# An image classifier's tower on one core: the router's steps first, rectification shared otherwise, one layer turned, and fillers moved

### What is the reference?

```python
h = tokens(x); h = concat(cls, h)                       # (32, 65, 64)
h = h + attention(layernorm(h))                         # 8 heads
# first ffn: 8 dense experts, weighed for each of the 65 positions
feat = mean(x, axis=0); w = softmax(feat @ Wr + br)     # router, (65, 8)
h1 = relu(bn(einsum('bfd,edh->bfeh', x, W1) + b1))
h2 = relu(bn(einsum('bfeh,ehk->bfek', h1, W2) + b2))
y  = einsum('bfeh,ehd->bfed', h2, Wo) + bo
h = h + einsum('bfed,fe->bfd', y, w)
# second mixer: state-space convolution, its kernel from 1/(g - lambda) at 65 roots
h = h + causal_conv(u, K) + D * u
# second ffn: top-1 of 8 experts, capacity 1.25 T / 8
pos = (cumsum(one_hot) * one_hot).sum(-1) - 1
buf[idx, pos] = x; y = (relu(buf @ w1 + b1) @ w2 + b2)[idx, pos] * prob
h = h + y
```

### What was edited?

In the units each matmul waits for the half that it reads instead of for both. VectorE keeps the rectification of one half for units 0 and 1 alone. The router's steps stand ahead of unit work in every engine's program, and the state-space kernel's arithmetic and window rows behind it. The last group's third layer yields tokens on the partitions, with the output bias summed in. The set-up for the expert queue, the denominators and two reciprocals move. Fillers go at the start, and others come before and in the experts.

```diff
# ScalarE: relu1 waits by halves; relu2 takes both halves from unit 2 on
-                if k >= 2:
-                    sc.wait_ge(l2_done, 2 * (k - 1))
                 for r in range(2):
+                    if k >= 2:
+                        sc.wait_ge(l2_done, 2 * (k - 2) + r + 1)
...
-                for r in range(1 if k < SHARED else 2):
+                for r in range(1 if k in ON_VECTOR else 2):
...
+            sc.activation(g_inv, g_winv, ACT.Square, bias=wl[:, 1:2]).then_inc(g_sq, 1)
+            sc.wait_ge(r_done, 1)
+            sc.activation(rr[0:D, :, :], ...
...
             relu1(3)
-            relu2(2)
             turned(1, 3)
+            bent_by_scalar(2, 0)
             sc.wait_ge(rt_max, 1)
             sc.activation(rt[:, 8:16], bank(5, NE, L, D), ACT.Exp, ...
+            bent_by_scalar(2, 1)
...
             relu1(6)
+            mixed(0)
             relu2(5)
             relu1(7)
-            mixed(0)
             relu2(6)
+            mixed(1)
             relu2(7)
-            mixed(1)
+            mixed(2)
             normed3(0)
-            mixed(2)
             normed3(1)
-            mixed(3)
             normed3(2)
# VectorE
+            ve.wait_ge(g_sq, 1)
+            ve.tensor_scalar(g_inv, g_inv, wl[:, 2:3], None, ALU.add).then_inc(g_den, 1)
             ve.wait_ge(pos_done, 1)
...
             var(0, 1)
-            ve.wait_ge(g_sq, 1)
-            ve.tensor_scalar(g_inv, g_inv, wl[:, 2:3], None, ALU.add).then_inc(g_den, 1)
+            recips(2)
             scale(0, 1)
...
-                if p in RECIP:
+                if p in RECIP[2:]:
                     recips(1)
...
             bent(0)
+            attended(3)
+            mean(1, 3)
+            var(1, 3)
             ve.wait_ge(c2_done, 1)
             bend(c2[:, :], 1).then_inc(c2_mid, 1)
             at_roots(1)
-            attended(3)
-            mean(1, 3)
-            var(1, 3)
-            at_roots(2)
             scale(1, 3)
             bent(1)
-            windows_row()
+            at_roots(2)
...
-            bent(2)
             ve.wait_ge(lg_done, 1)
             ve.tensor_reduce(rt[:, 0:1], bank(5, NE, L, D), X, ALU.max, negate=True).then_inc(rt_max, 1)
+            windows_row()
...
             weigh(0)
             weigh(1)
-            bent(4)
-            output_bias()
+            first_weighed()
             weigh(2)
             first_fed()
             weigh(3)
             weigh(4)
+            output_bias()
+            weigh(5)
             fed(0)
-            weigh(5)
+            weigh(6)
             shift3(0)
-            weigh(6)
+            weigh(7)
             fed(1)
-            weigh(7)
+            first_windows()
             shift3(1)
-            first_windows()
+            fed(2)
+            fed(3)
+            shift3(2)
+            first_convolved()
+            scale(2, 3)
             ve.memset(onebf[:, :], 1.0).then_inc(set_v, 1)
...
-            fed(2)
-            first_convolved()
-            shift3(2)
-            fed(3)
-            scale(2, 3)
...
                 choice(s)
-                if s:
-                    share(1)
+                share(s)
                 places(s)
                 if s == 0:
-                    share(0)
                     shift(1)
# TensorE
-            keep_warm(4, 9)
+            keep_warm(4, 4)
             pe.wait_ge(wp_in, 16)
...
             turn_tokens(1)
-            keep_warm(1, 4)
             prepare(0, 0)
...
             def layer3(k):
+                if k == 2 * G - 2:
+                    pe.matmul(bank(5, GP * D)..., wtd[:, 0, :], bof broadcast, start=True, stop=False)
                 for q in range(2):
+                    pe.wait_ge(wm_ok, 2 * k + q + 1)
+                    if g < G - 1:
+                        m = pe.matmul(ps[D * q:D * q + D, 4 + g % 2, :], wof[:, 2 * s + q, :], h2[k][q], ...)
+                    else:
+                        for j in range(GP):
+                            m = pe.matmul(bank(5, D, 128, D * j), h2[k][q][:, 128 * j:128 * j + 128],
+                                          wof[:, 2 * s + q, :], start=False, stop=(s == 1 and q == 1 and j == GP - 1))
...
             layer1(3)
+            pe.wait_ge(o_add, G)
+            turn_norm(1, 3)
+            features(range(PAIRS - GP, PAIRS)).then_inc(ft_done, 1)
             layer2(2)
+            pe.wait_ge(ft_ok, 2)
+            pe.matmul(bank(5, NE, L, D), feat[:, :], wra[:, :], start=True, stop=True).then_inc(lg_done, 1)
             pe.wait_ge(at_ok, 1)
             ...
             layer1(4)
             pe.wait_ge(w_ok, 1)
             ...                       # router weights turned and spread
+            layer2(3)
             layer1(5)
+            layer3(0)
             layer2(4)
-            layer3(0)
...
-            turn_mixed(G - 1)
-            pe.wait_ge(y3_cp, G)
-            keep_warm(4, 5)
+            pe.wait_ge(y3_cp, G - 1)
+            keep_warm(4, 4)
+            pe.wait_ge(y_add, G)
+            keep_warm(4, 6)
...
             pe.wait_ge(ic_ok, 1)
+            pe.wait_ge(sc_mid, 16)
+            keep_warm(7, 6)
             pe.wait_ge(sc_near, 16)
-            keep_warm(0, 6)
+            keep_warm(7, 3)
+            pe.wait_ge(sc_out, 16 * (PAIRS - 1))
+            keep_warm(7, 3)
...
             for e in range(NE + 2):
                 if e < NE:
                     turn_slots(e)
+                if e in (1, 2):
+                    keep_warm(7, 1)
...
-RECIP = (0, 2, 3, 5, 6, 7, 8, 9)
-SHARED = 5
+RECIP = (0, 1, 2, 3, 4, 5, 6, 7)
+ON_VECTOR = (0, 1)
```

More of the change, by code:

```diff
@@ L254, in build @@
         cc_done, ic_ok = sem("cc_done"), sem("ic_ok")
-        z_out, sc_near, sc_out, xe_one = sem("z_out"), sem("sc_near"), sem("sc_out"), sem("xe_one")
+        z_out, sc_mid, sc_near, sc_out, xe_one = (sem(n) for n in ("z_out", "sc_mid", "sc_near", "sc_out", "xe_one"))
         xb_in = [sem(f"xb_in{i}") for i in range(len(XCH))]
@@ L297, in turn_bank, with by_vector @@
             return (0, 2, 6, 7)[g] if kind == 1 else 0
+        def by_vector(k):
+            return sum(j <= k for j in ON_VECTOR)
         def by_scalar(k):
-            return 2 * (k + 1) - min(k + 1, SHARED)
+            return 2 * (k + 1) - by_vector(k)
         def key_bank(g, k):
@@ L357, in _ @@
             sp.wait_ge(sc_near, 16)
-            sp.wait_ge(sc_out, 16 * PAIRS)
+            sp.wait_ge(sc_mid, 16)
+            sp.wait_ge(sc_out, 16 * (PAIRS - 1))
             for q, (e0, n) in enumerate(XCH):
@@ L468, in _ @@
                                       in_=up[:, c + 1, :], in_offset=None, bounds_check=NE * SL - 1,
-                                      oob_is_err=False).then_inc(sc_near if c == PAIRS - 3 else sc_out, 16)
+                                      oob_is_err=False).then_inc({PAIRS - 5: sc_mid, PAIRS - 3: sc_near}.get(c, sc_out), 16)
             po.wait_ge(ic_ok, 1)
@@ L550, in relu1, with bent_by_scalar @@
                                   scale=bna[:, 0, a:a + 1]).then_inc(r1_ok, 1)
-            def relu2(k):
-                for r in range(1 if k < SHARED else 2):
[L554 to L557, removed]
+            def bent_by_scalar(k, r):
+                a = 2 * (k % 2) + r
+                sc.wait_ge(l2_done, 2 * k + r + 1)
+                sc.activation(h2[k][r], bank(2 + r), ACT.Relu, bias=bna[:, 3, a:a + 1],
+                              scale=bna[:, 2, a:a + 1]).then_inc(r2_ok, 1)
+            def relu2(k):
+                for r in range(1 if k in ON_VECTOR else 2):
+                    bent_by_scalar(k, r)
             def mixed(g):
@@ L567, in _ @@
             sc.activation(gg[:, :], lsb, ACT.Exp, scale=-1.0).then_inc(g_exp, 1)
-            sc.wait_ge(r_done, 1)
-            sc.activation(rr[0:D, :, :], bank(6, NPOS, D).unsqueeze(1).broadcast_to([D, 2, NPOS]), ACT.Relu).then_inc(r_cp, 1)
             sc.wait_ge(g_lam, 3)
@@ L572, in _ @@
             sc.activation(g_inv, g_winv, ACT.Square, bias=wl[:, 1:2]).then_inc(g_sq, 1)
+            sc.wait_ge(r_done, 1)
+            sc.activation(rr[0:D, :, :], bank(6, NPOS, D).unsqueeze(1).broadcast_to([D, 2, NPOS]), ACT.Relu).then_inc(r_cp, 1)
             embedded(0)
@@ L987, in _, with first_weighed @@
             ve.tensor_copy(wtd[:, 1, :], bank(5, 1, NE, 128 + D).broadcast_to([NE, 128])).then_inc(wtt_cp, 1)
-            bent(3)
             ve.wait_ge(wb_done, 1)
             ve.tensor_copy(wb[:, :, :], bank(7, EP * L).rearrange("p (a l) -> p a l", a=EP)).then_inc(wb_cp, 1)
[L991 to L995, removed]
+            ve.wait_ge(wb_cp, 1)
+            def first_weighed():
+                ve.tensor_copy(bow[:, :], bank(7, D, 128, EP * L)).then_inc(wb_cp, 1)
+                ve.wait_ge(c2_mid, 1)
+                ve.tensor_tensor(c2w[:, :, :], c2[:, :].unsqueeze(2).broadcast_to([128, EP, 128]),
+                                 wb[:, :, D:L].broadcast_to([128, EP, 128]), ALU.mult).then_inc(c2_ok, 1)
             def weigh(k):
@@ L1001, in weigh @@
```

(74 more changed lines are left out.)

### Where does the old version spend its time?

The page is one execution under the profiler, slowest core; times in us unless marked ns, Lnnn a source line. Parts: engine busy times, 40 slices in busy tenths (PEclk is TensorE's granted clock), DMA queues, the critical chain, the costliest instruction groups (busy, mean ns, idle before and its releaser), DMA issues.

```text
span 251.2 us, 4667 instructions
## 1 busy us (share of the span) xinstructions
PE 183.7 (73%) x1766; PEld 117.8 (47%) x1766; DVE 154.5 (62%) x499; ACT 94.6 (38%) x180; POOL 100.1 (40%) x113
## 2 busy tenths in 40 slices
PE   4998669898898977898897777998400789828800
PEld 3865224453435654443333357987300558615700
DVE  4469435999999889794883872167610018735840
ACT  2331564626667436776566350026400032111000
POOL 5023302464566745233000424022677402770772
PEclk9999999999999999999999997555555599975555
DMA  6999000000000110002699400040011170000000
GB/s 210 386 431 361 30 3 0 0 3 0 4 0 4 45 52 3 0 0 46 123 219 201 129 0 3 3 86 4 32 53 44 25 219 1 5 17 6 16 19 13
DMA packets 12092, 17.54 MB, mean 70 GB/s; under 512 B 7847, under 2 KB 10572, under 8 KB 11366
## 3 DMA queue, kind: packets, MB, share of 16 engines
q1 hardware_dynamic: 10407, 15.51, 20.6%
q0 software_dynamic: 1376, 1.48, 2.1%
q10 hardware_dynamic: 288, 0.27, 0.4%
HBM read 12.87 MB, written 4.75 MB: 70 GB/s over the span
## 4 chain that ended last, share of the span: by engine, by line
PE 39%; issue 19%; POOL 15%; DVE 13%; ACT 6%; DMA 4%; another core or an unknown queue 1%; POOLq 1%; SPq 0%; DVEq 0%; ACTq 0%
PE ps L1594 5%; PE ps L1235 5%; PE ps L1248 4%; POOL expert_slots L467 4%; PE ps L1669 3%; POOL out L480 3%; POOL lrs L390 2%; PE ps L1679 2%; POOL rx L397 2%; PE ps L1413 2%; DMA rv<-expert_slots 2%; PE ps L1400 2%; PE ps L1620 2%; PE ps L1276 1%; PE ps L1294 1%
## 5 line engine op out<-in xcount | busy, mean ns | idle before, releaser
L1235 PE MATMUL ps<-c_sb 128*128 128x256 f32 x66 | 20.2, 468 | 19.2 <-DMA expert_slots<-rx,ixs 15.7
L480 POOL DMA_INDIRECT out<-rv x24 | 23.0, 959 | 25.7 <-DVE rv L1217 19.3
L397 POOL TENSOR_TENSOR rx<-rxt,rc 128x512 f32<-128x512 f32 x16 | 17.2, 1077 | 35.8 <-DVE rc L849 35.8
L390 POOL TENSOR_TENSOR lrs<-lvs,expo 128x4 f32<-128x4 f32 (+1 forms) x12 | 14.4, 1199 | 30.8 <-DVE lvs L698 30.8
L1235 PEld LDWEIGHTS ps<-c_sb 128*128 128x128 f32 x66 | 15.1, 238 | 21.9 <-issue 15.8
L1224 DVE TENSOR_SCALAR rz<-ps 128x336 f32<-128x336 f32 x8 | 4.0, 502 | 26.6 <-PE ps L1669 26.6
L467 POOL DMA_INDIRECT expert_slots<-rx,ixs x16 | 15.8, 987 | 9.6 <-issue 9.6
L1669 PE MATMUL ps<-rz,rx 65*128 65x336 f32 x32 | 14.5, 560 | 6.6 <-issue 3.9
L666 ACT COPY rz<-ps 64x336 f32<-64x336 f32 x8 | 3.4, 432 | 41.2 <-PE ps L1661 35.2
L838 DVE TENSOR_REDUCE mx<-ps 128x8 f32<-128x512 f32 x16 | 10.8, 677 | 7.5 <-PE ps L1362 7.3
L1679 PEld LDWEIGHTS ps<-rxt,rz 128*112 128x112 f32 x96 | 13.9, 226 | 1.9 <-issue 0.9
(11 more groups left out here) (268 smaller groups left out, 417.9 us busy)
## 6 DMA issues: line engine op xcount, KB each, us to landing
rx<-in_x SPq DMA_DIRECT2D x3, 1536.0 KB, 13.6
rxt<-kernel_windows SPq DMA_DIRECT2D x2, 1024.0 KB, 10.0
rxt<-in_x SPq DMA_DIRECT2D x1, 1536.0 KB, 20.4
expert_slots<-rxt SPq DMA_DIRECT2D x8, 170.6 KB, 16.8
kernel_windows<-kx SPq DMA_DIRECT2D x1, 1024.0 KB, 8.6
rv<-expert_slots SPq DMA_DIRECT2D x3, 341.2 KB, 4.9
rx<-in_w SPq DMA_DIRECT2D x1, 520.0 KB
rz<-in_qkvu SPq DMA_DIRECT2D x1, 518.0 KB, 10.3
```

What stands on the lines that cost most here:

```text
L390: po.tensor_tensor(lrs[:, v, 0], lvs[:, v, 0], expo[:, 0:wide(g)], ALU.pow).then_inc(ln_pow, 1)
L397: po.tensor_tensor(pp[p % 2].rearrange("p (h j) -> p h j", h=NH), sx[p % 3].rearrange("p (h j) -> p h j", h=NH), rc[:, p % 3].unsqueeze(2) ...
L480: po.indirect_dma_start(out=tokens_out, out_offset=bass.IndirectOffsetOnAxis(ap=row, axis=0), in_=xb[0:SP, k, D:2 * D], in_offset=None, bo ...
L1235: pe.matmul(bank(b, 256), ident, c128[:, 0:256], start=True, stop=True)
```

### What were the times without the change?

| what | value |
|---|---|
| median of 3 runs | 254.74 us (253.33 to 256.96) |
| profiled execution, its span | 253.29 us, 251.2 us |
| TensorE busy | 183.7 us (73%) |
| VectorE busy | 154.5 us (62%) |
| ScalarE busy | 94.6 us (38%) |
| GpSimd busy | 100.1 us (40%) |
| mean granted TensorE clock | 0.848 of full speed |

### What was expected?

No single engine was taken to bound the whole kernel; four stages each had another limit. Terms 1.2 + 1.5 + 3 + 0.3 + 2.2 = 8.2 us off 254.7 us gave 246.5 us, range 239.5 to 252.

### What happened to the run time?

New time over old: 0.972, so faster.

The changed kernel takes 246.07 us (median of 10 runs, 245.30 to 251.17); the kernel before, on the same chip, 255.69 us (10 runs, 252.21 to 258.12). The ratio is 0.972 (95% interval 0.966 to 0.978): faster by over 2%. The medians hold every execution; the ratio leaves out those in which TensorE was granted clearly less clock than in the others.

A forecast was written before the change was run, and what follows sets the result against it.

The forecast's parts named there:

- The start, 1.2 us: Before the first group's transposes: removing four fillers of 1.89 us, ahead of which the transposes stood waiting, saves 1.2 us.
- A reciprocal out of the attention loop, 1.5 us: Attention loop: of two reciprocals of 1.77 us moved out, only the one not in an idle stretch counts, 1.5 us.
- The loop that VectorE bounds: Attention loop: VectorE was taken as its limit, so moving one reciprocal out was to save 1.5 us.
- Router and units, 3 us at the convolution's start: Between attention and convolution: the router can lead by up to 4 us; 3 us counted at the convolution's start.
- falls as before: Convolution: TensorE's clock was expected to fall as in the kernel before; no saving was counted.
- The experts' router, 0.3 us: Router of the experts: saves 0.3 us, with the scatter of 16 tiles staying as it is.
- The experts' gap, 2.2 us: Experts' output scatter: a 6.12 us gap nearly all goes if fillers hold TensorE's clock, left open; 2.2 us counted.
- strongest way to slower: Fewer start fillers drop attention's clock early, ScalarE limits the units, the experts' gap grows: 261 us; slower given 0.03.

### Why was the prediction right, and where its terms were not?

The forecast was 246.5 us, with 8.2 us off 254.7; measured were 246.07 us, a ratio of 0.972, and 7.1 us between the two profiled spans. **The gain has three main causes of like size: the fillers at the start no longer stand in front of ready work (2.4 us, shown by putting them back: 248.29 us for 246.07), the units and the router are rearranged (the convolution starts 2.36 us sooner after the first row maximum), and fuller fillers before the convolution keep its clock whole for 2 us longer (1.7 us).** The number came out by luck, for the errors cancelled. By the four stretches that add up to the 7.1 us, the forecast had 1.2 us to the first row maximum where 2.81 were measured, 4.5 from there to the convolution's start where 2.36 were, nothing in the convolution where 1.73 were, and 2.5 behind it where 0.20 were.

- *The start, 1.2 us.* Right mechanism, too small. The forecast looked at the four fillers before the first group's turn, 1.89 us, and counted 1.2 of them; the turn's operand was ready at 22.21 us and the turn ran at 23.84, so they cost 1.6. The five that also went ahead of the first embedding were left out of the sum; with them the embedding started at 12.02 us for 14.04, and the first row maximum at 27.76 for 30.57. With all nine back in the changed kernel it was at 30.16.
- *A reciprocal out of the attention loop, 1.5 us.* Wrong. From the first row maximum to the end of attention took 71.04 us before (30.57 to 101.61) and 70.89 after (27.76 to 98.65). VectorE was busy 61.25 us of that before and 56.79 after: 4.5 us of its work left the loop, and the loop became 0.15 us shorter. "The loop that VectorE bounds" was the failed step; a busy share of 86% is not a bound.
- *Router and units, 3 us at the convolution's start.* Nearly right, 2.36 us, but not by the path given. The forecast took its room from the wait between the last group's addition (109.16 us) and its turn (115.50). That wait only went from 6.34 to 5.20 us (104.29 to 109.49). More came from the addition itself, which VectorE's order had held back: it runs 76.53 us after the row maximum for 78.59. The weights came 2.97 us sooner (87.85 us after the row maximum for 90.82). The clock then fell to 1.2 GHz for 3.4 us right behind them and took 1.6 us back: an execution with only the convolution's fillers as before, in which it did not fall there, started the convolution 29.82 us after the weights instead of 31.40. With the old order put back the convolution started 0.66 us later than in the changed kernel, and 2.23 us later than in the execution without the fall. With the new order alone in the kernel before no gain could be measured (251.64 to 258.41 us). The waits by halves, the shares of rectification, the turned third layer and VectorE's moved work brought the other 1.70 us together; which of them did is not shown.
- *The convolution's clock "falls as before".* Wrong: this term was missing. It fell 4.1 us after the start for 2.0, and the convolution took 10.49 us for 12.22. With the old five fillers it took 12.4 us again and the kernel 248.27 us (246.59 to 251.36). In all eight profiled executions five fillers go with 12.2 to 12.4 us and ten with 10.5 to 11.3.
- *The experts' router, 0.3 us.* About right. From the convolution's last addition to the first scatter into the slots it takes 12.31 us for 12.72, and 0.30 us of that is lost again before the first scatter out, with fillers now also between the experts (14.04 us after the last scatter into the slots for 13.74).
- *The experts' gap, 2.2 us.* Wrong as a mechanism. The 6.12 us gap in the output scatter was put down to TensorE's falling clock. The clock was whole in the experts until 222.5 us before and until 216.0 us after, and the gap stayed at 5.93 us. Its beginning lies ahead of the fall, and TensorE was busy for only 2.37 of the 5 us before 215; so the fall may follow from the gap rather than make it. What the fillers do is another thing. With the experts' old fillers put back the clock rose for only 3.4 us in the profiled execution, and three of four executions took 249.78 to 250.89 us. Over all kernels 13 of 32 executions with the old fillers ran at a mean clock of 0.81 or less, those of the kernel before at 255.70 to 258.80 us, and none of 36 with the new ones. The medians, 9.6 us apart where the profiled spans are 7.1 apart, agree with this; the ratio leaves it out.

The forecast's strongest way to slower, an early fall of the clock in attention for want of fillers, did not happen: the clock was whole through attention in the profiled execution, and in the four of the changed kernel with one part put back. It fell there for 3.4 us, at 36.0 us, in two of the three with the start of the kernel before. Putting the nine fillers back into the changed kernel did not bring that fall about; what does, no run tells.

### What carries over to other kernels?

A filler costs the time from when the work behind it is ready to its own end; nine fillers of 4.0 us cost 2.4 us here. Compare the end of the fillers with the time at which the next operand lands, and keep only those that end before. Where it pays is directly ahead of a stretch that lets the clock fall by itself: five more fillers ahead of this convolution ended 0.13 us before its operand was ready and gave back 1.7 us (0.9 to 1.9 over the profiled executions).

When small serial steps are gathered into one block to bring a result forward, look at the clock behind the block as well as at the result: here it took back 1.6 of 2.2 us. And an engine busy for 86% of a stretch is a bound only if the next wait really ends on it: 4.5 us less work for VectorE moved the end by 0.15 us here.

### What did the runs show of the hardware?

TensorE's clock fell from 2.4 to 1.2 GHz while the engine was at work all the time. In the changed kernel each microsecond from 147.0 to 157.0 has TensorE busy for 0.99 us or more by the profile, with small matmuls (64 rows, 16 columns), and the clock fell at 151.1. It fell in the convolution of all eight profiled executions. The Trainium skill, page "TensorE: Matmul & The Clock Gate", Part 1, says that the default state is throttled and that activity releases the throttle. The rise agrees with it: the clock rose at 192.1, after fillers from 186.5 on. The page's practical advice is about idle gaps, and the fall in the convolution shows that a stretch without a gap in the profile can lose the clock too.

In all six executions profiled with a held clock one gap of 5.7 to 6.1 us opened in the output scatter, behind the same expert. What led to it began while the clock was still whole. Timeline of the changed kernel:

```profile
209.08 0.45 PE L1688 MATMUL ps<-c_sb,rv 112*64 112x112 f32 x3
...
211.15 1.30 PE L1706 MATMUL ps<-rxt,rz 128*112 128x64 f32 x12
212.28 0.45 PE L1688 MATMUL ps<-c_sb,rv 112*64 112x112 f32 x3
213.15 0.43 ACT L675 COPY rz<-ps 64x336 f32<-64x336 f32 x1 [5.73 <-PE ps L1688]
...
221.72 0.36 DVE L1220 TENSOR_TENSOR rv<-ps,rxt 112x192 f32<-112x192 f32 x1 [4.49 <-PE ps L1706]
221.77 0.43 ACT L675 COPY rz<-ps 64x336 f32<-64x336 f32 x1 [6.71 <-remote]
```

By the program's order the matmuls at 211.15 are the fifth expert's last layer and those at 212.28 the eighth's turn. Their readers are the rows at 221.72 and 221.77: they start 9 us later, within 0.05 us of each other. The first late one is the copy at 213.15: it reads the seventh's turn, whose record ends at 209.53, and the four copies before it had started within 0.05 us of the ends of theirs. The clock fell at 216.0, in the middle of that. In the two profiled executions whose experts ran at half the clock but for 3.4 us near their start there was no such gap, and an expert took 4.98 us. So the fall of the clock does not explain the gap's beginning. Whether the records of TensorE run ahead of its real work there, or its results were announced late, no run here tells; it stays open, and with it a wait of 5.9 us in GpSimd's scatter.
